# Attention's context split: its lower half moved from two GpSimd operations to one VectorE operation

## The chip, the cores and the metric

The kernel runs on one core of one Trainium2 chip. The metric is the device time of one execution in microseconds (us); lower is better. Engines are named as the profile names them: PE is TensorE (PEld its weight loads), DVE is VectorE, ACT is ScalarE, POOL is GpSimd, SP is SyncE, which issues the DMAs.

## The reference, cut to what matters

A gated cross-attention block followed by a gated channel-mix block, on x and ctx of 64 batches x 256 tokens x 512 features. The context gives keys and values:

```
Q = layernorm(x) @ Wq.T + bq;  K = ctx @ Wk.T + bk;  V = ctx @ Wv.T + bv      # 16 heads of 32
attn = softmax(Q K^T / sqrt(32));  x1 = x + tanh(g0) * ((attn V) @ Wo.T + bo)
out = x1 + tanh(g1) * channel_mix(layernorm(x1))
```

Nothing of the channel mix is touched by the change.

## The kernel before, in words

The attention pass runs first (up to about 2,400 us), the channel mix after it. To keep float32 accuracy, each operand of a product is split into an upper half (rounded to the matmul's format) and a lower half (what the rounding left), and a product is three matmuls: upper x upper, upper x lower, lower x upper. For the context of batch b the split is: `ctx_scale` is a power of two per batch; ACT writes `ctx_hi = ctx_raw * ctx_scale` (L549); POOL multiplies `ctx_raw` by `ctx_scale` in place (L442) and then subtracts `ctx_hi` to give `ctx_lo` (L444). Each of the three comes in two halves of 128 partitions x 512 elements, so four POOL operations a batch.

The work is a software pipeline written out by hand. One step s takes 16 slots k = 0..15, one for each head, and every engine walks the same slots in its own fixed order, held together by semaphores alone. In step s, for different batches:

- PE, slot k: `weighted` (probabilities times values, L937 to L940) of head k-3 of batch s-2 (in slots 0 to 2: heads 13 to 15 of batch s-3), `scores_t` (L915) of head k of batch s-2, `scores` (L956) of some heads of batch s-1, and a quarter of a projection: `keys` (L986 to L988) of batch s in slots 0 to 3, `values` in 4 to 7, `queries` in 8 to 11, `output` (L1028 to L1030) of batch s-3 in 12 to 15. x of batch s is transposed (L976) in slots 1 and 3. `keys` in slot 0 waits for both halves of `ctx_lo`; in slot 2 for `xn_lo` of the first 128 tokens.
- ACT, slot k: two exponentials of head k (`probs_hi` L500, `probs` L507); `context_hi` (L549) for batch s+1 in slots 8 and 11; `normalised` (`x_sb` L554, two operations) for batch s+1 at the end of slot 15.
- POOL, slot k: `probs_lo = probs - probs_hi` (L435) of head k; `bias` (L451) in slots 10 and 14; `var_eps` and `rstd` (L469, L471) of batch s+1 in slot 13; `context_lo` for batch s+1 in slots 9 and 12. `probs` has two buffers, so `probs` of head u waits for `probs_lo` of head u-2.
- DVE: row maxima (L815) in slots 1 to 11, `normalise` (L770, L771, L779) of a pair of heads in each odd slot, `statistics` and `variance` (L823, L827) of batch s+1 in slots 11 and 12, `layer_norm` (`centre`, L831, which needs `rstd` from POOL) at the end of slot 15, `residual` (L665) in slot 14 and in slot 0 of the next step, and the lower halves of the other splits.
- SP: `load_context` of batch s+2 at the start of step s, after both `ctx_lo` halves of batch s are done (they free the `ctx_raw` buffer, of which there are two).

DVE's slots 12 to 15 of a steady step are, in order: `projected_lo` (`parts_q`, L799), `variance` (L827), `context_top` (L735), `max_row` (L845), `normalise`, `residual` (L665), `normalise`, `centre` (L831), and then `residual` of slot 0 and `xn_lo` (L792) of slot 1.

Of the kernel before, what the change touches and what calls it, by code (L numbers as in the profile page):

```python
# [19 lines left out]
P = 128  # L20
# [4 lines left out]
ALU = mybir.AluOpType  # L25
ACT = mybir.ActivationFunctionType
AX = mybir.AxisListType
F32 = mybir.dt.float32
# [6 lines left out]
def attention_pass(nc, psum, early, eye_sb, minus_half, mix_weights, x, ctx_t, g, wq_t, bq, wk_t, bk, wv_t, bv,  # L35
# [3 lines left out]
    B, S, D = x.shape  # L39
    C = D // P  # L40
# [30 lines left out]
    with ExitStack() as scope:  # L71
        def sb(name, shape, dt):
            return scope.enter_context(nc.sbuf_tensor(name, shape, dt))

        def sem(name):
            return scope.enter_context(nc.semaphore(name))


        def over(names):

            with ExitStack() as early:
                return {n: early.enter_context(nc.sbuf_tensor(f"{n}_raw", [P, C, D], F32)) for n in names}

        raw = over("kq")
# [11 lines left out]
        ctx_hi = [sb(f"ctx_hi{i}", [P, C, S], F32R) for i in range(2)]  # L96
        mix_raw |= over(("mix_v",))
        ctx_lo = [sb(f"ctx_lo{i}", [P, C, S], F32R) for i in range(2)]
# [15 lines left out]
        ctx_raw = [sb(f"ctx_raw{i}", [P, C, S], F32) for i in range(2)]  # L114
# [16 lines left out]
        ctx_scale = sb("ctx_scale", [P, 2], F32)  # L131
# [50 lines left out]
        xt_lo = sem("xt_lo")  # L182
        ctx_in = [sem(f"ctx_in{i}") for i in range(2)]
        ctx_hi_ready = sem("ctx_hi_ready")
        ctx_scaled = sem("ctx_scaled")
        ctx_lo_ready = sem("ctx_lo_ready")
        k_psum = sem("k_psum")
        k_hi_ready = sem("k_hi_ready")
# [51 lines left out]
        def run(eng, step):  # L240


            for s in range(-1, FIRST_STEADY):
                step(s, s)
            with eng.Fori(0, (LAST_STEADY - FIRST_STEADY) // 2) as i:
                for j in range(2):
                    step(2 * i + (FIRST_STEADY + j), FIRST_STEADY + j)
            for s in range(LAST_STEADY, B + 4):
                step(s, s)

        def has(n):
            return 0 <= n < B

        def loaded(b, n):

            return DMA_INC // 2 * (b + 2 - n % 2)
# [12 lines left out]
        def mix_quarters(n):  # L269

            def quarter(rows, columns):
                return mix_raw["mix_" + n][:, 2 * rows:2 * rows + 2, columns * D // 2:(columns + 1) * D // 2]
            return quarter
# [11 lines left out]
        def split_mix_lo(n, done):  # L285

            hi, lo = mix_weights["hi"][n], mix_weights["lo"][n]
            if n != "r":
                nc.vector.tensor_tensor(lo[:, :, :], mix_raw["mix_" + n][:, :, :], hi[:, :, :].bitcast(F32),
                                        ALU.subtract).then_inc(done, 1)  # L290
                return
            for (out, src), (upper, _) in zip(receptance_parts(lo), receptance_parts(hi)):
                last = nc.vector.tensor_tensor(out, src, upper.bitcast(F32), ALU.subtract)
            last.then_inc(done, 1)
# [136 lines left out]
        @block.gpsimd  # L431
        def _(pool):
            def probs_rest(b, n, u):
                pool.wait_ge(probs_ready, H * b + u + 1)
                nc.gpsimd.tensor_tensor(probs_lo[u % HALVES][:, :, :], probs[u % 2][:, :, :], probs_hi[u % HALVES][:, :, :],  # L435
                                        ALU.subtract).then_inc(probs_lo_ready, 1)

            def context_lo(b, n, half):
                pool.wait_ge(ctx_hi_ready, 2 * b + half + 1)
                cs = slice(half * C // 2, (half + 1) * C // 2)  # L440
                raw = ctx_raw[n % 2][:, cs, :]
                nc.gpsimd.tensor_tensor(raw, raw, ctx_scale[:, n % 2:n % 2 + 1].unsqueeze(2).to_broadcast([P, C // 2, S]), ALU.mult).then_inc(ctx_scaled, 1)  # L442
                pool.wait_ge(ctx_scaled, 2 * b + half + 1)
                nc.gpsimd.tensor_tensor(ctx_lo[n % 2][:, cs, :], ctx_raw[n % 2][:, cs, :],  # L444
                                        ctx_hi[n % 2][:, cs, :].bitcast(F32), ALU.subtract).then_inc(ctx_lo_ready, 1)

            def bias(b, n, j):
                if n == 0 and j == 0:
                    pool.wait_ge(bias_ready, 2)
                pool.wait_ge(res_in[j], DMA_INC * (b + 1))  # L450
                nc.gpsimd.tensor_tensor(res[j][:, :], res[j][:, :], out_bias[:, :], ALU.add).then_inc(res_biased, 1)  # L451

            def step(s, n):
                if n == 0:
                    pool.wait_ge(w_lo_ready["k"], 1)
                    pool.wait_ge(w_lo_ready["q"], 1)
                    for i, stack in enumerate(k_stack):
                        nc.gpsimd.memset(stack[MROW:SROWS, :, :], -MAX_UNIT).then_inc(minus_rows, 1)
                        pool.wait_ge(minus_rows, i + 1)
                for k in range(H):  # L460
                    if k in (9, 12) and has(n + 1):
                        context_lo(s + 1, n + 1, (k - 9) // 3)
                    if k in (10, 14) and has(n - 3):
                        bias(s - 3, n - 3, (k - 10) // 4)
                    if k == 13 and has(n + 1):
                        if n == -1:
                            pool.wait_ge(consts, 2)
                        pool.wait_ge(ln_step, 2 * T * (s + 2))
                        nc.gpsimd.tensor_tensor(var_eps[:, :], mean_var[:, :, 1], eps[:, :], ALU.add).then_inc(var_ready, 1)  # L469
                        pool.wait_ge(var_ready, s + 2)  # L470
                        nc.gpsimd.tensor_tensor(rstd[:, :], var_eps[:, :], minus_half[:, 0:T], ALU.pow)\  # L471
                            .then_inc(rstd_ready, 1)
                    if has(n - 2):
                        probs_rest(s - 2, n - 2, k)
                if n == B + 1:
                    receptance_sums()

            def receptance_sums():

                quarter = mix_quarters("r")  # L480
                pool.wait_ge(mix_in["r"], DMA_INC)
                pool.wait_ge(st_psum, H * (B - 1))
                for i, a, b in ((1, quarter(0, 1), quarter(0, 0)), (3, quarter(1, 1), quarter(0, 1)),
                                (2, quarter(1, 1), mix_sums[:, 1, :, :]), (0, quarter(1, 0), mix_sums[:, 2, :, :])):
                    if i in (2, 0):
                        pool.wait_ge(mix_summed, 1 if i == 2 else 3)
                    nc.gpsimd.tensor_tensor(mix_sums[:, i, :, :], a, b, ALU.subtract).then_inc(mix_summed, 1)

            run(pool, step)

        @block.scalar
# [127 lines left out]
        def _(dve):  # L619
# [42 lines left out]
            def residual(b, j):  # L662
                dve.wait_ge(o_psum, 2 * b + j + 1)
                dve.wait_ge(res_biased, 2 * b + j + 1)
                nc.vector.tensor_tensor(res[j][:, :], acc[j][:, :], res[j][:, :], ALU.add).then_inc(x1_ready, 1)  # L665
# [44 lines left out]
            def value_bounds(k):  # L710
# [4 lines left out]
                if k == 8:  # L715
# [9 lines left out]
                    dve.wait_ge(bound_step, 16)  # L725
                    nc.vector.reciprocal(v_scale[:, :], v_unit[:, :]).then_inc(bound_step, 1)

            def context_maximum(b, n):
                dve.wait_ge(ctx_in[n % 2], loaded(b, n))
                nc.vector.tensor_reduce(cmax[:, :], ctx_raw[n % 2][:, :, :].rearrange("p c t -> p (c t)"), AX.X, ALU.max,  # L730
                                        apply_absolute_value=True).then_inc(cmax_ready, 1)
# [102 lines left out]
            def step(s, n):  # L834
                for k in range(H):
# [33 lines left out]
                    if (n, k) == (-1, 4):  # L869
                        dve.wait_ge(biases_in, 3 * DMA_INC)  # L870
                        nc.vector.tensor_reduce(fold[:, :], eye_sb[:, :].rearrange("p (i q) -> p q i", q=FOLD), AX.X,
                                                ALU.max).then_inc(fold_ready, 1)
                        context_maximum(0, 0)
                        context_top(0)
                    if k == 9 and has(n + 2):
                        context_maximum(s + 2, n + 2)
# [21 lines left out]
                        mix_weights_ready(n, k)  # L898
                    if k == 14 and has(n - 3):
                        residual(s - 3, 0)  # L900

            run(dve, step)
            dve.wait_ge(mix_ready, 5)

# [850 lines left out]
```

## Time and profile before

| | |
|---|---|
| median of 3 runs | 3552.61 us (3549.45 to 3555.43) |
| the profiled execution: its time, its span | 3551.02 us, 3549.2 us |
| PE busy | 3435.7 us (97% of the span) |
| DVE busy | 2710.8 us (76%) |
| ACT busy | 2634.9 us (74%) |
| POOL busy | 1918.3 us (54%) |
| one steady step of the attention pass (`variance` at 1506.28, then at 1542.74) | 36.46 us |
| attention pass, slices 2 to 27 of 40 | POOL 6 to 7 tenths busy |
| channel mix, slices 28 to 40 | POOL 1 to 2 tenths busy |

The busy time of PE includes modelled ends of pipelined matmuls, so a short wait shows as a longer distance between the starts of two matmuls and often as no idle time at all.

### The profile page before, as it was taken

The numbers are of one execution on the slowest core, as the hardware profiler recorded it, in microseconds if no ns is written. First come the engines' busy times: TensorE is split into PE (matmuls) and PEld (weight loads), VectorE is DVE, ScalarE is ACT, GpSimd is POOL, SyncE is SP. The second block draws the span as 40 slices with busy tenths as digits, with TensorE's granted clock in tenths as the row PEclk, the third lists the DMA queues.
The fourth block names the chain that finished last, engine by engine and source line by source line (L and its number), as shares of the span: only waits on it lengthen the run. The fifth ranks groups of instructions, "written<-read, shape, count | busy, mean of one in ns | idle before, by whom it ended". The sixth has DMA issues, their size and how long they took to land. (4 is left out here: it accounts for less than half of the span.)

```text
span 3549.2 us, 87772 instructions
## 1 busy us (share of the span) xinstructions
PE 3435.7 (97%) x28948; PEld 2924.2 (82%) x28948; DVE 2710.8 (76%) x5995; ACT 2634.9 (74%) x4556; POOL 1918.3 (54%) x1706
## 2 busy tenths in 40 slices
PE   5999999999999999999999999986999999999999
PEld 4788888888888888888888888865888888888888
DVE  6787777778777777878777787766777777777776
ACT  3787877878777787787778778775667676676765
POOL 3677676767767676777767677672221212212122
PEclk9999999999999999999999999997999999999999
DMA  4435444444444444344444435331211212112110
GB/s 136 133 115 144 120 138 124 129 137 114 144 120 140 122 129 137 114 144 121 140 122 130 137 114 144 117 118 54 72 51 67 70 48 71 53 65 71 47 71 36
DMA packets 412463, 377.94 MB, mean 106 GB/s; under 512 B 31858, under 2 KB 326898, under 8 KB 412403
## 3 DMA queue, kind: packets, MB, share of 16 engines
q1 hardware_dynamic: 412402, 377.16, 35.3%
q8 instruction: 36, 0.59, 0.1%
q14 instruction: 25, 0.20, 0.0%
HBM read 242.30 MB, written 134.22 MB: 106 GB/s over the span
## 5 line engine op out<-in xcount | busy, mean ns | idle before, releaser
L435 POOL TENSOR_TENSOR probs_lo<-probs,probs_hi 128x512 f16<-128x512 f32 x1024 | 1182.7, 1163 | 590.1 <-ACT probs L507 589.9
L500 ACT ACTIVATE probs_hi<-bank,exp_scale 128x512 f16<-128x512 f32 x1024 | 703.6, 687 | 247.6 <-PE bank L915 234.6
L507 ACT ACTIVATE probs<-bank,exp_scale 128x512 f32<-128x512 f32 x1024 | 706.8, 690 | 80.0 <-POOL probs_lo L435 80.0
L815 DVE TENSOR_REDUCE row_max<-bank 128x2 f32<-128x512 f32 x1024 | 666.0, 681 | 11.4 <-PE bank L956 8.6
L1310 POOL TENSOR_TENSOR tanh_r<-tanh_r,y_sb 128x512 f32<-128x512 f32 x128 | 174.2, 1393 | 817.5 <-DVE tanh_r L1535 817.5
L956 PE MATMUL bank<-k_stack,q_stack 96*128 96x256 f16 x2048 | 397.5, 276 | 8.2 <-DVE row_max L815 5.9
L915 PE MATMUL bank<-q_stack,k_stack 97*128 97x256 f16 x2048 | 394.9, 274 | 2.4 <-DMA q_stack<-max_row 1.4
L937 PE MATMUL bank<-v_sb,probs_hi 128*128 128x65 f16 x2048 | 320.5, 197 | 37.5 <-POOL probs_lo L435 26.4
L937 PEld LDWEIGHTS bank<-v_sb,probs_hi 128*128 128x128 f16 x2048 | 197.4, 96 | 173.7 <-issue 79.3
L986 PE MATMUL bank<-ctx_hi,wk_hi 128*128 128x256 f32 x1024 | 311.0, 304 | 11.4 <-POOL ctx_lo L444 10.5
L986 PE MATMUL bank<-xn_hi,wq_hi 128*128 128x256 f32 x1024 | 310.3, 303 | 0.1
L940 PE MATMUL bank<-v_sb,probs_hi 128*128 128x65 f16 x2048 | 309.9, 191 | 0.0
L938 PE MATMUL bank<-v_sb,probs_lo 128*128 128x33 f16 x2048 | 300.0, 181 | 0.0
L939 PE MATMUL bank<-v_sb,probs_lo 128*128 128x33 f16 x2048 | 296.3, 178 | 0.0
L987 PE MATMUL bank<-xn_lo,wq_hi 128*128 128x256 f32 x1024 | 289.7, 283 | 0.0
L987 PE MATMUL bank<-ctx_lo,wk_hi 128*128 128x256 f32 x1024 | 288.7, 282 | 0.0
L988 PE MATMUL bank<-ctx_hi,wk_lo 128*128 128x256 f32 x1024 | 288.1, 281 | 0.0
L988 PE MATMUL bank<-xn_hi,wq_lo 128*128 128x256 f32 x1024 | 287.9, 281 | 0.0
L1645 PE MATMUL bank<-fr_hi,mr_hi 128*128 128x256 f32 x896 | 260.2, 290 | 1.3 <-ACT r_first L1350 1.3
L1645 PE MATMUL bank<-fr_hi,mr_lo 128*128 128x256 f32 x896 | 252.3, 282 | 0.0
L1645 PE MATMUL bank<-fr_lo,mr_hi 128*128 128x256 f32 x896 | 252.0, 281 | 0.0
L956 PEld LDWEIGHTS bank<-k_stack,q_stack 96*128 96x128 f16 x2048 | 158.7, 98 | 103.5 <-DVE row_max L815 40.1
(178 smaller groups left out, 10939.8 us busy)
## 6 DMA issues: line engine op xcount, KB each, us to landing
k_stack<-parts_dram SPq DMA_DIRECT2D x384, 128.0 KB, 2.8
q_stack<-parts_dram SPq DMA_DIRECT2D x384, 128.0 KB, 2.9
ctx_raw<-in_ctx_t SPq DMA_DIRECT2D x64, 512.0 KB, 4.3
x_sb<-in_x SPq DMA_DIRECT2D x128, 256.0 KB, 3.2
parts_dram<-parts_k SPq DMA_DIRECT2D x128, 256.0 KB, 3.0
parts_dram<-parts_q SPq DMA_DIRECT2D x128, 256.0 KB, 2.5
res<-in_x SPq DMA_DIRECT2D x128, 256.0 KB, 2.8
x_dram<-res SPq DMA_DIRECT2D x128, 256.0 KB, 2.9
```

The lines of the kernel that those rows point to most:

```text
L435: nc.gpsimd.tensor_tensor(probs_lo[u % HALVES][:, :, :], probs[u % 2][:, :, :], probs_hi[u % HALVES][:, :, :], ALU.subtract).then_inc(prob ...
L500: nc.scalar.activation(probs_hi[u % HALVES][:, :, :].rearrange("p a t -> p (a t)"), st_bank[u % 2][:, :], ACT.Exp, scale=exp_scale[:, n % ...
L507: nc.scalar.activation(probs[u % 2][:, :, :].rearrange("p a t -> p (a t)"), st_bank[u % 2][:, :], ACT.Exp, scale=exp_scale[:, n % 2:n % 2 ...
L815: nc.vector.tensor_reduce(row_max[:, u, :], s_bank[u % 2][:, :].rearrange("p (j t) -> p j t", j=T), AX.X, ALU.max).then_inc(max_ready, 1)
L915: last = nc.tensor.matmul(st_bank[u % 2][:, t * S:(t + 1) * S], k_stack[n % 2][0:SROWS, u, t * P:(t + 1) * P], q_stack[n % 2][0:SROWS, u, ...
L937: nc.tensor.matmul(out, probs_hi[u % HALVES][:, 0, cols], v[0], start=True, stop=False)
L940: last = nc.tensor.matmul(out, probs_hi[u % HALVES][:, 1, cols], v[1], start=False, stop=True)
L956: last = nc.tensor.matmul(s_bank[u % 2][:, j * S:(j + 1) * S], q_stack[n % 2][0:KROWS, u, j * P:(j + 1) * P], k_stack[n % 2][0:KROWS, u, : ...
L986: nc.tensor.matmul(out, w_hi[w][:, i, cols], act_hi[:, i, :], start=(i == 0), stop=False)
L987: nc.tensor.matmul(out, w_hi[w][:, i, cols], act_lo[:, i, :], start=False, stop=False)
L988: last = nc.tensor.matmul(out, w_lo[w][:, i, cols], act_hi[:, i, :], start=False, stop=(i == C - 1))
L1645: last = nc.tensor.matmul(bank[:, j, :], left, right["r"][:, RIGHT[i], f, :], start=(fresh and j == f == k == 0), stop=(j == f == 1 and k ...
```

## The change

`ctx_lo` is written by one DVE operation for each half, which computes `ctx_raw * ctx_scale - ctx_hi`; `ctx_raw` is no longer scaled in place, and the semaphore between POOL's two operations goes. The operations stand in DVE's slots 13 and 14 of the step before the batch's own, at the end of the slot: after `normalise` in slot 13 and after `residual` in slot 14. POOL's slots 9 and 12 keep only `probs_lo`.

```
@@ POOL
-            def context_lo(b, n, half):
-                pool.wait_ge(ctx_hi_ready, 2 * b + half + 1)
-                cs = slice(half * C // 2, (half + 1) * C // 2)
-                raw = ctx_raw[n % 2][:, cs, :]
-                nc.gpsimd.tensor_tensor(raw, raw, ctx_scale[:, n % 2:n % 2 + 1].unsqueeze(2).to_broadcast([P, C // 2, S]), ALU.mult).then_inc(ctx_scaled, 1)
-                pool.wait_ge(ctx_scaled, 2 * b + half + 1)
-                nc.gpsimd.tensor_tensor(ctx_lo[n % 2][:, cs, :], ctx_raw[n % 2][:, cs, :],
-                                        ctx_hi[n % 2][:, cs, :].bitcast(F32), ALU.subtract).then_inc(ctx_lo_ready, 1)
@@ POOL, step
-                    if k in (9, 12) and has(n + 1):
-                        context_lo(s + 1, n + 1, (k - 9) // 3)
@@ DVE
+            def context_lo(b, n, half):
+                dve.wait_ge(ctx_hi_ready, 2 * b + half + 1)
+                cs = slice(half * C // 2, (half + 1) * C // 2)
+                nc.vector.scalar_tensor_tensor(out=ctx_lo[n % 2][:, cs, :], in0=ctx_raw[n % 2][:, cs, :],
+                                               scalar=ctx_scale[:, n % 2:n % 2 + 1],
+                                               in1=ctx_hi[n % 2][:, cs, :].bitcast(F32), op0=ALU.mult,
+                                               op1=ALU.subtract).then_inc(ctx_lo_ready, 1)
@@ DVE, step, the last entry of the slot
+                    if k in (13, 14) and has(n + 1):
+                        context_lo(s + 1, n + 1, k - 13)
```

## Rows read from the trace of the kernel before

**Rows 1.** Window, its us, busy of PE, PEld, DVE, ACT, POOL; PEclk; DMA.

```profile
200.00:2300.00 2100.00, 2075.54 (x20355) 1753.72 (x20355) 1651.57 (x4025) 1676.59 (x2932) 1505.10 (x1377) 1.00 0.44 129
```

**Rows 2.** What L937 (PE and PEld) waited for, 200 to 2300 us: total us, times.

```profile
  POOL probs_lo L435: 72.7, 184
```

**Rows 3.** Timeline of PE around one step's end: start us, duration us, engine, line.

```profile
1506.42 0.40 PE L1030 MATMUL bank<-wo_hi,o_lo 128*128 128x512 f32 x1
1506.66 0.20 PE L937 MATMUL bank<-v_sb,probs_hi 128*128 128x65 f16 x1
...
1508.27 0.40 PE L1030 MATMUL bank<-wo_hi,o_lo 128*128 128x512 f32 x1
1508.72 0.19 PE L937 MATMUL bank<-v_sb,probs_hi 128*128 128x65 f16 x1
...
1510.31 0.40 PE L1030 MATMUL bank<-wo_hi,o_lo 128*128 128x512 f32 x1
1510.71 0.20 PE L937 MATMUL bank<-v_sb,probs_hi 128*128 128x65 f16 x1
...
1512.34 0.28 PE L987 MATMUL bank<-ctx_lo,wk_hi 128*128 128x256 f32 x1
1512.46 0.28 PE L988 MATMUL bank<-ctx_hi,wk_lo 128*128 128x256 f32 x1
1513.07 0.20 PE L937 MATMUL bank<-v_sb,probs_hi 128*128 128x65 f16 x1 [0.34 <-POOL probs_lo L435]
...
1516.20 0.36 PE L986 MATMUL bank<-ctx_hi,wk_hi 128*128 128x256 f32 x1
```

**Rows 4.** Timeline of POOL over the same stretch.

```profile
1506.16 1.29 POOL L444 TENSOR_TENSOR ctx_lo<-ctx_raw,ctx_hi 128x512 fp32r<-128x512 f32 x1
1507.42 1.15 POOL L435 TENSOR_TENSOR probs_lo<-probs,probs_hi 128x512 f16<-128x512 f32 x1
1508.54 0.19 POOL L469 TENSOR_TENSOR var_eps_a<-mean_var_a,eps_a 128x2 f32<-128x2 f32 x1
1508.80 0.71 POOL L471 TENSOR_TENSOR rstd_a<-var_eps_a,minus_half 128x2 f32<-128x2 f32 x1
1509.48 1.17 POOL L435 TENSOR_TENSOR probs_lo<-probs,probs_hi 128x512 f16<-128x512 f32 x1
1510.60 1.28 POOL L451 TENSOR_TENSOR res<-res,out_bias 128x512 f32<-128x512 f32 x1
```

**Rows 5.** Timeline of ACT over the same stretch.

```profile
1504.46 0.71 ACT L507 ACTIVATE probs<-bank,exp_scale 128x512 f32<-128x512 f32 x1
...
1510.68 0.69 ACT L507 ACTIVATE probs<-bank,exp_scale 128x512 f32<-128x512 f32 x1 [0.64 <-POOL probs_lo L435]
1511.27 1.51 ACT L554 ACTIVATE x_sb<-x_sb,centre_a,rstd_a 128x512 f32<-128x512 f32 x2
```

**Rows 6.** Timeline of DVE over the same stretch.

```profile
1506.28 0.24 DVE L827 BATCH_NORM_AGGREGATE mean_var_a<-stats_a 128x2 f32<-128x6 f32 x2
...
1506.77 0.16 DVE L770 RECIPROCAL inv_sum<-bank 128x4 f32<-128x4 f32 x1
...
1507.49 0.68 DVE L665 TENSOR_TENSOR res<-bank,res 128x512 f32<-128x512 f32 x1
...
1509.55 1.12 DVE L831 SCALAR_TENSOR_TENSOR centre_a<-mean_var_a,rstd_a 128x2 f32<-128x2 f32 x1 [0.64 <-POOL rstd_a L471]
...
1515.03 0.69 DVE L792 TENSOR_TENSOR xn_lo<-bank,xn_hi 128x512 fp32r<-128x512 f32 x1 [2.35 <-ACT xn_hi L515]
```

**Rows 7.** Timeline of DVE in the ramp: two splits of weights.

```profile
21.78 3.01 DVE L265 SCALAR_TENSOR_TENSOR wk_lo<-k_raw,wk_hi 128x2048 fp32r<-128x2048 f32 x1
...
26.96 2.35 DVE L265 SCALAR_TENSOR_TENSOR wq_lo<-q_raw,q_scale,wq_hi 128x2048 fp32r<-128x2048 f32 x1
```

**Rows 8.** Timeline of POOL in the ramp, beside the first of them.

```profile
21.61 1.03 POOL L442 TENSOR_TENSOR ctx_raw<-ctx_raw,ctx_scale 128x512 f32<-128x512 f32 x1
22.71 3.19 POOL L444 TENSOR_TENSOR ctx_lo<-ctx_raw,ctx_hi 128x512 fp32r<-128x512 f32 x1
```

More of the change, by code:

```diff
@@ L184, in attention_pass @@
         ctx_hi_ready = sem("ctx_hi_ready")
-        ctx_scaled = sem("ctx_scaled")
         ctx_lo_ready = sem("ctx_lo_ready")
```

## The prediction

> **What bounds the kernel now.** I read busy time by window first, then the waits, then the timelines of one step's end. In the steady attention pass PE is busy 2075.5 of 2100 us at a granted clock of 1.00, POOL 1505 and DVE 1652 [rows 1]. So PE sets the pace, and an edit on POOL or DVE can only pay by what PE waits for them. The reader is to see that there is such a wait: PE and its weight loads wait 72.7 us on `probs_lo` from POOL, 184 times in some 57 steps, about three times a step [rows 2] (the two queues overlap, so this is an upper figure, 1.27 us a step).
>
> How large it is for PE is read from the distance between starts. From the last matmul of `output` to the next L937 takes 0.24 us undisturbed (1506.42 to 1506.66), but 0.45 before slot 15 (0.21 too long) and 0.40 before slot 0 (0.16). Before slot 1 the distance is 0.61 us where the matmuls ahead of it run 0.12 apart (0.49 too long) [rows 3]. Together 0.86 us a step, all three ended by POOL: `probs_lo` of head 12 ends at 1508.57 and PE goes on at 1508.72; that of head 13 ends at 1510.65 and PE goes on at 1510.71 [rows 3, 4]. The profile also shows why POOL is late: head 12's probabilities were there at 1505.17 (1504.46 + 0.71) [rows 5], while POOL was at `ctx_lo` until 1507.45 and began `probs_lo` at 1507.42 [rows 4], 2.2 us late.
>
> **What is removed.** Two multiplications of 1.03 us [rows 8] and two subtractions of 1.29 us [rows 4]: 4.6 us of POOL a step, in slots 9 and 12, just ahead of the three stalls. The bias and `rstd` remain in slots 10, 13 and 14.
>
> **What is added.** Two DVE operations of 128x512. The same operation on 128x2048 from SBUF takes 2.35 us when POOL is silent [rows 7], a quarter of it is 0.59; a subtraction of 128x512 takes 0.69 [rows 6]. I take 0.75 each, a little over both. That is 1.5 us on an engine that idles 21% of a step of 36.5 us [rows 1], 7.8 us, but it stands ahead of `centre`, and from there runs a chain: `centre`, `x_sb` on ACT, transposes, `xn_hi`, `xn_lo`, `keys` of slot 2. `xn_lo` ends at 1515.72 (1515.03 + 0.69) and `keys` start at 1516.20 [rows 3, 6]: 0.48 us of slack, and PE wants to come 0.86 earlier.
>
> **Contention.** The new operation reads two tensors from SBUF, and the rows show what that means beside POOL. `wk_lo` took 3.01 us, while `wq_lo` of the same size took 2.35 [rows 7]: it began 0.17 us into a POOL multiplication ending at 22.64, so it really started 3.01 - 2.35 = 0.66 us late, at 22.44. POOL's subtraction behind it took 3.19 instead of 1.29 [rows 4, 8] and really started at 24.61, when `wk_lo` ended at 24.79. `centre`, two values a row, takes 1.12 us, from 0.07 us behind the start of a `probs_lo` to 0.02 us behind its end [rows 4, 6]. So such a DVE operation and a POOL operation exclude each other, whichever waits gets in before the next of the other, and the handover comes 0.14 to 0.20 us before the recorded end (0.14 if `centre` alone takes 0.16, the duration of a small operation such as the reciprocal [rows 6]).
>
> The Trainium skill, "SBUF — State Buffer", section "SBUF: two separate sides", says the same against this change: VectorE with two SBUF inputs and a GpSimd operation that reads SBUF hold one port pair exclusively, and the loser blocks fully for the whole instruction. The trace agrees on the exclusion (1.12 us for two values) but not on the last 0.14 to 0.20 us; what the full block would give is the first rival.
>
> **Step by step after the change** (clock of the old rows; PE's later starts shift by what it gains). `variance` ends at 1506.52. POOL has done head 12 by 1506.33 and waits for it. From `var_eps` to POOL's next operation are 0.94 us [rows 4], and a semaphore takes about 0.04 (`rstd` ends at 1509.51, `centre` starts at 1509.55): POOL asks for `probs_lo` of head 13 at 1507.50. DVE reaches the first `ctx_lo` at 1507.49 [rows 6], while `rstd` still runs, so it is first in line. Then: first `ctx_lo` 1507.49 to 1508.24; head 13 on POOL from 1508.06 to 1509.23; DVE's `residual` meanwhile to 1508.8; second `ctx_lo` from 1509.03 to 1509.78; bias from 1509.60 to 1510.88; DVE's `normalise` (0.72, the distance 1506.77 to 1507.49) to 1510.4; `centre` from 1510.74 to 1510.90. `x_sb` starts at 1510.94, not 1511.27 (ACT's last exponential is done by then: 1510.68 less its wait of 0.64, plus 0.69, is 1510.73 [rows 5]). So the chain comes 0.33 us earlier and lets `keys` of slot 2 start at 1515.72 - 0.33 + 0.04 = 1515.43; PE without stalls would be there at 1516.20 - 0.86 = 1515.34. Gain: 0.77 us a step.
>
> The other customers: `keys` of slot 0 needs the second `ctx_lo`, ready 1509.78, and comes after the L937 of slot 0, at 1510.34 (1510.71 - 0.37) or later. Head 14's `probs_lo` runs 1510.9 to 1512.05, wanted at 1512.21 (1513.07 - 0.86). The context load waits for `ctx_lo`, 2.3 us later than before, but is wanted only in the next step's slot 9, some 25 us on: no cost. The row maxima stand in slots 1 to 11, no new operation among them.
>
> **The sum.** Steps 3 to 62 have all of it: 60 x 0.77 = 46 us. In the ramp the first `keys` wait for `ctx_lo`, done at 25.90 [rows 8]; now `wk_lo` runs 2.35 us undisturbed between the two `ctx_lo`, done about 0.5 us earlier. The channel mix changes by nothing. 3551.0 - 46.5 = 3504.5; the median of the runs stands 1.6 us above the profiled execution, so about 3505 us. With no contention it would be 60 x 0.86, 3501.
>
> **Rivals.**
> 1. *The exclusion is complete, the handover at the recorded end.* Each of the four handovers ahead of `centre` then comes 0.14 to 0.20 later, and `x_sb` starts at about 1511.67 (+0.40 on before): `keys` at 1516.16, gain about 0: 3550. Halfway (handovers of 0.10) it is 0.4 us a step, 3527. For it: it is how the skill's rule reads. Against: the two durations of the ramp. Halfway or so 0.20, none 0.06.
> 2. *POOL goes first, slower.* If head 13 starts before the first `ctx_lo` asks (margin 0.01 to 0.05 us), the first `ctx_lo` runs 1508.5 to 1509.25, bias 1509.1 to 1510.35, the second 1510.15 to 1510.9, head 14 to 1511.9, `centre` to 1511.9: `x_sb` 0.65 us later than before, `keys` of slot 2 at 1516.41 instead of 1516.20. 60 x 0.21 = +13 us: 3565. It decides when POOL beats DVE by those hundredths; against it is that `rstd` still holds the way when DVE asks. 0.10.
> 3. *The operation is slow.* At 1.3 us each, the same walk puts `x_sb` at 1512.04 (+0.77) and `keys` at 1516.53: +0.33 us a step, 3572. Against: 1.15 ns an element for 2048 of the same kind [rows 7]. 0.04. The Trainium skill, "Vector Engine (DVE) Microarchitecture Reference", "7. Points that are easy to get wrong", has this operation with two SBUF sources that are not bf16 at half throughput; the trace does not show it.
>
> **How the numbers follow.** The forecast has 0.60, its own range 3493 to 3516 (0.6 to 0.95 us a step). With the halfway case that is 0.80, so the range reaches from 3491 to 3540. A measurement of this kernel tells about 0.2%, 7 us, from no change: faster 0.80; same 0.06 (rival 1 in full); slower 0.14 (rivals 2 and 3).
>
> **What would show it.** L442 and L444 gone from POOL; the new DVE line at 0.75 us when free, the first of a pair near that and the second near 1.0 (it asks at 1508.74); POOL's head 13 and the bias of slot 14 longer than 1.17 and 1.28 by up to 0.6; L937's wait on `probs_lo` from 72.7 to under 15 us; step 36.5 to about 35.7 us; a new small wait of L986 on `xn_lo`. It is wrong if `centre` ends later than before relative to `variance` (4.15 us), or if PE waits for `ctx_lo` or `x_sb`.

## The result and the profile after

The changed kernel takes 3518.19 us (median of 5 runs, 3515.86 to 3519.81) against 3552.61 us before (median of 5): ratio 0.9902, 95% interval 0.9887 to 0.9916. That is 34 us faster, where 47.6 were predicted (3505): the direction is right, the size 0.72 of the forecast. The time lies inside the wide range of the prediction (3491 to 3540), but 2 us above the range that it gave for its own forecast (3493 to 3516). The profiled span is 3516.4 us, 32.8 less than before.

First the busy time of 200 to 2300 us after the change (columns as in [rows 1]), and what L935 waited for, which is L937 of before ([rows 2]; after the change PE's and DVE's line numbers are 2 to 4 lower).

```profile
200.00:2300.00 2100.00, 2099.28 (x20724) 1781.42 (x20723) 1734.22 (x4207) 1691.59 (x2986) 1332.89 (x1171) 1.00 0.46 132
```

```profile
  POOL probs_lo L434: 15.8, 58
```

PE is busy 2099.3 of 2100 us, POOL 172 us less, DVE 83 us more; PE's waits for `probs_lo` fell from 72.7 to 15.8 us. Where the 32.8 us are is read from the transposes of the row maxima, one in each step. Timeline of PE before, the 1st, 2nd, 4th, 61st and last of them:

```profile
83.02 0.29 PE L963 MATMUL bank<-eye_sb,row_max 128*32 128x128 f32 x1 [0.78 <-DVE row_max L815]
115.16 0.29 PE L963 MATMUL bank<-eye_sb,row_max 128*32 128x128 f32 x1
...
189.95 0.27 PE L963 MATMUL bank<-eye_sb,row_max 128*32 128x128 f32 x1
...
2271.58 0.27 PE L963 MATMUL bank<-eye_sb,row_max 128*32 128x128 f32 x1
...
2375.37 0.41 PE L963 MATMUL bank<-eye_sb,row_max 128*32 128x128 f32 x1
```

and the same five after:

```profile
83.65 0.29 PE L961 MATMUL bank<-eye_sb,row_max 128*32 128x128 f32 x1 [0.79 <-DVE row_max L811]
120.40 0.28 PE L961 MATMUL bank<-eye_sb,row_max 128*32 128x128 f32 x1
...
194.82 0.27 PE L961 MATMUL bank<-eye_sb,row_max 128*32 128x128 f32 x1
...
2239.14 0.27 PE L961 MATMUL bank<-eye_sb,row_max 128*32 128x128 f32 x1
...
2340.77 0.41 PE L961 MATMUL bank<-eye_sb,row_max 128*32 128x128 f32 x1
```

Fifty-seven steps lie between the 4th and the 61st: 36.52 us each before, 35.86 after, so -0.66 a step and -37.3 together; the last three give -2.2. Up to the 4th the changed kernel is 4.9 us *later*, nearly all of it between the 1st and the 2nd (36.75 instead of 32.14 us). The stretch behind the last is 1.8 us longer, at a granted clock of 0.79 instead of 0.81 over its first 125 us. 4.9 - 37.3 - 2.2 + 1.8 = -32.8.

One step's end after the change, first DVE (answers to [rows 6]):

```profile
1487.54 0.24 DVE L823 BATCH_NORM_AGGREGATE mean_var_a<-stats_a 128x2 f32<-128x6 f32 x2
...
1488.75 0.74 DVE L719 SCALAR_TENSOR_TENSOR ctx_lo<-ctx_raw,ctx_scale,ctx_hi 128x512 fp32r<-128x512 f32 x1
...
1490.01 1.06 DVE L719 SCALAR_TENSOR_TENSOR ctx_lo<-ctx_raw,ctx_scale,ctx_hi 128x512 fp32r<-128x512 f32 x1
...
1491.72 0.52 DVE L827 SCALAR_TENSOR_TENSOR centre_a<-mean_var_a,rstd_a 128x2 f32<-128x2 f32 x1
...
1496.04 0.69 DVE L788 TENSOR_TENSOR xn_lo<-bank,xn_hi 128x512 fp32r<-128x512 f32 x1 [3.02 <-ACT xn_hi L503]
```

then POOL (answers to [rows 4]):

```profile
1488.13 0.71 POOL L459 TENSOR_TENSOR rstd_a<-var_eps_a,minus_half 128x2 f32<-128x2 f32 x1
1488.81 1.71 POOL L434 TENSOR_TENSOR probs_lo<-probs,probs_hi 128x512 f16<-128x512 f32 x1
1490.47 1.75 POOL L441 TENSOR_TENSOR res<-res,out_bias 128x512 f32<-128x512 f32 x1
1492.18 2.28 POOL L434 TENSOR_TENSOR probs_lo<-probs,probs_hi 128x512 f16<-128x512 f32 x2
```

and ACT and PE (answers to [rows 5] and [rows 3]):

```profile
1492.27 1.52 ACT L542 ACTIVATE x_sb<-x_sb,centre_a,rstd_a 128x512 f32<-128x512 f32 x2 [0.59 <-DVE centre_a L827]
```

```profile
1491.37 0.40 PE L1028 MATMUL bank<-wo_hi,o_lo 128*128 128x512 f32 x1
1491.61 0.21 PE L935 MATMUL bank<-v_sb,probs_hi 128*128 128x65 f16 x1
...
1493.33 0.28 PE L986 MATMUL bank<-ctx_hi,wk_lo 128*128 128x256 f32 x1
1493.45 0.20 PE L935 MATMUL bank<-v_sb,probs_hi 128*128 128x65 f16 x1
...
1496.44 0.38 PE L954 MATMUL bank<-k_stack,q_stack 96*128 96x256 f16 x2
1496.78 0.39 PE L984 MATMUL bank<-ctx_hi,wk_hi 128*128 128x256 f32 x1
```

The stalls of L937 are gone: the distance is 0.24 us before slots 15 and 0, where it was 0.45 and 0.40, and 0.12 before slot 1, where it was 0.61. A new one stands before `keys` of slot 2: `xn_lo` ends at 1496.73 and L984 starts at 1496.78, 0.34 us behind L954, 0.20 more than the 0.14 between the same two in slot 1 before the change (1513.96 and 1514.10). The waits list it over 200 to 2300 us, beside ACT's wait for `centre`:

```profile
ACT x_sb L542 <- DVE centre_a L827: 34.3, 58, 0.6
PEld bank L984 <- DVE xn_lo L788: 14.3, 58, 0.2
```

(Columns: total us, times, the longest.) The table below counts from the end of `variance` (V) and gives the length of a step as the distance of the maxima's transposes.

### The profile page after: what moved, and what is told of

It is laid out like the page before. It is cut to its first block and busy times, and to the rows that moved or that the text cites. A ratio compares the mean times of both kernels' runs of the same rounds, so it can differ in the third digit from the quotient of the medians.

```text
span 3516.4 us, 87586 instructions
## 1 busy us (share of the span) xinstructions
PE 3425.4 (97%) x28948; PEld 2924.2 (83%) x28948; DVE 2773.5 (79%) x6123; ACT 2617.6 (74%) x4556; POOL 1693.9 (48%) x1450
## 5 line engine op out<-in xcount | busy, mean ns | idle before, releaser
L434 POOL TENSOR_TENSOR probs_lo<-probs,probs_hi 128x512 f16<-128x512 f32 x1024 | 1218.3, 1193 | 820.4 <-ACT probs L495 820.2
L954 PE MATMUL bank<-k_stack,q_stack 96*128 96x256 f16 x2048 | 397.0, 275 | 6.8 <-DVE row_max L811 5.9
L935 PE MATMUL bank<-v_sb,probs_hi 128*128 128x65 f16 x2048 | 321.6, 197 | 12.3 <-POOL probs_lo L434 4.9
L984 PE MATMUL bank<-ctx_hi,wk_hi 128*128 128x256 f32 x1024 | 312.8, 305 | 17.2 <-DVE ctx_lo L719 15.4
L984 PE MATMUL bank<-xn_hi,wq_hi 128*128 128x256 f32 x1024 | 310.6, 303 | 0.1
L935 PEld LDWEIGHTS bank<-v_sb,probs_hi 128*128 128x128 f16 x2048 | 197.3, 96 | 121.1 <-issue 70.4
L937 PE MATMUL bank<-v_sb,probs_lo 128*128 128x33 f16 x2048 | 296.5, 178 | 0.0
L788 DVE TENSOR_TENSOR xn_lo<-bank,xn_hi 128x512 fp32r<-128x512 f32 x128 | 88.6, 692 | 220.4 <-ACT xn_hi L503 220.4
```

The lines of the kernel that those rows point to most:

```text
L935: nc.tensor.matmul(out, probs_hi[u % HALVES][:, 0, cols], v[0], start=True, stop=False)
L954: last = nc.tensor.matmul(s_bank[u % 2][:, j * S:(j + 1) * S], q_stack[n % 2][0:KROWS, u, j * P:(j + 1) * P], k_stack[n % 2][0:KROWS, u, : ...
L984: nc.tensor.matmul(out, w_hi[w][:, i, cols], act_hi[:, i, :], start=(i == 0), stop=False)
```

## The experiments

Nine runs were made, each beside the kernel before on the same chip; the medians are of 4 or 5 executions. Seven of them are in the table, e8 and e9 are the changed kernel and e4 once more. "Step" is the mean over 56 steady steps of the profiled execution, the times behind V are those of one steady step (before the change the steps alternate a little: in the one of [rows 4 to 6] `centre` ends at 4.15 and `x_sb` starts at 4.75).

| | median us | ratio to before (95%) | step us | centre ends, V + | x_sb starts, V + | keys, slot 2, V + |
|---|---|---|---|---|---|---|
| before | 3552 to 3554 | | 36.52 | 4.22 | 4.83 | 9.73 |
| changed | 3518.19 | 0.9902 (0.9887 to 0.9916) | 35.87 | 4.45 | 4.48 | 8.99 |
| e1 no ctx_lo work | 3499.05 | 0.9846 (0.9833 to 0.9860) | 35.60 | 3.46 | 3.78 | 8.78 |
| e2 one SBUF input | 3523.67 | 0.9915 (0.9902 to 0.9929) | 36.01 | 4.59 | 4.62 | 9.14 |
| e3 both engines | 3596.64 | 1.0127 (1.0111 to 1.0142) | 37.26 | 4.95 | 5.55 | 10.50 |
| e4 first batches on POOL | 3513.62 | 0.9893 (0.9878 to 0.9908) | 35.86 | 4.45 | 4.49 | 9.01 |
| e5 bias earlier | 3509.42 | 0.9878 (0.9863 to 0.9893) | 35.75 | 4.32 | 4.36 | 8.87 |
| e6 centre earlier | 3531.36 | 0.9935 (0.9922 to 0.9949) | 36.03 | 2.75 | 3.78 | 9.28 |
| e7 half on each engine | 3498.26 | 0.9842 (0.9828 to 0.9855) | 35.60 | 4.00 | 4.04 | 8.78 |

**e1: POOL relieved, nothing on DVE.** Edit, in DVE's `context_lo`:

```
+                if n >= 2:
+                    nc.vector.memset(ctx_lo[n % 2][:, half * C // 2, 0:1].bitcast(F32), 0.0).then_inc(ctx_lo_ready, 1)
+                    return
```

> From batch 2 on, ctx_lo is not computed: a memset of one column by DVE stands in its place, so POOL is relieved and DVE pays nothing. Theory A (what the change gained is POOL's relief, and what is missing of the 0.86 us a step is the longer way of DVE to centre, x_sb and xn_lo, for which keys in slot 2 now wait 0.2 us): the step falls from 35.86 to about 35.67 us, L984 (keys) no longer waits for xn_lo, about 3507 us (11 below the changed kernel). Rival B (35.86 us is PE's own pace, and the 0.86 was read too large): the step stays at 35.86 and the time at 3518. The ramp is as in the changed kernel in both.

Measured: 3499.05 us, step 35.60. That is theory A, with more gain than it gave (35.67 and 3507). The relief is worth 0.92 us a step, a little more than the 0.86 read from the three stalls, and `keys` of slot 2 start 0.21 us earlier than in the changed kernel. So 0.27 us a step is what DVE's two operations cost, on an engine that idled a fifth of its time before the change. Of these, 0.21 stand before `keys` of slot 2; by the mean starts of the steady steps in the two traces, the other 0.06 come behind them, at the transposes of x in slot 3, for a reason that no run looked for. The `centre` of e1 (1.14 us for two values) still waits out a whole POOL operation. Of the 19 us to the changed kernel, 2.9 lie ahead of the 4th transpose, where no difference was expected.

**e2: the same duration, without the exclusion.** Edit:

```
+                if n >= 4:
+                    nc.vector.bn_stats(idle_stats[:, n % 2, half, :],
+                                       ctx_raw[n % 2][:, cs, :].rearrange("p c t -> p (c t)")).then_inc(ctx_lo_ready, 1)
+                    return
```

> From batch 4 on, ctx_lo is not computed: a bn_stats of the same 128x512 elements (0.68 us, one SBUF input) stands in its place on DVE, so its duration stays and its exclusion with POOL goes. Theory A1 (the exclusion of ctx_lo makes the chain late: the second ctx_lo waits 0.3 us): centre ends 0.2 to 0.3 us earlier against variance, the step falls to about 35.67, 3507 us. Theory A2 (centre is itself an operation with two SBUF inputs and ends when the POOL operation that it meets ends; without the exclusion of ctx_lo POOL is simply one operation further on when centre asks): centre ends 4.4 to 4.6 us after variance as now (4.46), the step stays within 0.1 of 35.86, 3513 to 3523 us.

Measured: 3523.67 us, step 36.01: not faster than the changed kernel (the intervals overlap, but its step is 0.14 us longer, and the two profiles of the changed kernel agree on theirs, 35.87 and 35.87), although no operation in the place of the split shuts POOL out or waits. Theory A1 is out; A2 has `centre` right, and its step and time are a little above what it gave (35.96 and 3523 at the most). Timelines of DVE and of POOL:

```profile
1454.44 0.24 DVE L829 BATCH_NORM_AGGREGATE mean_var_a<-stats_a 128x2 f32<-128x6 f32 x2
...
1456.84 0.68 DVE L722 BATCH_NORM_STATS2 idle_stats<-ctx_raw 128x6 f32<-128x512 f32 x1
...
1458.17 1.10 DVE L833 SCALAR_TENSOR_TENSOR centre_a<-mean_var_a,rstd_a 128x2 f32<-128x2 f32 x1
```

```profile
1455.72 1.17 POOL L436 TENSOR_TENSOR probs_lo<-probs,probs_hi 128x512 f16<-128x512 f32 x1
1456.84 1.29 POOL L443 TENSOR_TENSOR res<-res,out_bias 128x512 f32<-128x512 f32 x1
1458.09 2.29 POOL L436 TENSOR_TENSOR probs_lo<-probs,probs_hi 128x512 f16<-128x512 f32 x2
```

The operations that stand in for the split take 0.68 us each and do not wait. But `centre` asks at 1458.17, 0.08 us behind the start of the next `probs_lo`, and gets in when that ends. In the changed kernel it asks 0.45 us later and ends 0.14 us earlier, because the exclusion has also moved POOL's boundaries: there the bias ends at V + 4.44 and lets `centre` in, here it has ended at V + 3.45, just before `centre` asks. What counts is at which boundary of POOL `centre` is served, and where that boundary lies.

**e3: the price without the relief.** Edit to the kernel before (its POOL operations stay):

```
+            def context_again(b, n, half):
+                dve.wait_ge(ctx_hi_ready, 2 * b + half + 1)
+                cs = slice(half * C // 2, (half + 1) * C // 2)
+                nc.vector.scalar_tensor_tensor(out=spare[:, cs, :], in0=ctx_hi[(n + 1) % 2][:, cs, :].bitcast(F32),
+                                               scalar=ctx_scale[:, n % 2:n % 2 + 1],
+                                               in1=ctx_hi[n % 2][:, cs, :].bitcast(F32), op0=ALU.mult,
+                                               op1=ALU.subtract).then_inc(again, 1)
+                    if k in (13, 14) and has(n + 1) and n >= 3:
+                        context_again(s + 1, n + 1, k - 13)
```

> The kernel before with its four POOL operations kept, and for batches 4 to 63 two DVE operations of the new kind (two SBUF inputs, 128x512, result unused) in slots 13 and 14 beside them: the price of the DVE side without POOL's relief. Theory A: each shuts POOL out once for about 0.55 us just where POOL is late by 2 us, and the second stands ahead of centre: 0.5 to 1.5 us a step, 3582 to 3640 us. Rival (DVE's 7.8 us of idle time a step hide them): 3552 us.

Measured: 3596.64 us, +0.74 us a step. The same two operations cost nearly three times as much beside a POOL that is late as beside one that is not. The first waits out head 12's `probs_lo` and then holds up the chain of `rstd` and head 13. DVE, then POOL:

```profile
1496.83 1.69 DVE L734 SCALAR_TENSOR_TENSOR spare<-ctx_hi,ctx_scale 128x512 fp32r<-128x512 f32 x1
```

```profile
1496.81 1.16 POOL L438 TENSOR_TENSOR probs_lo<-probs,probs_hi 128x512 f16<-128x512 f32 x1
1497.93 0.64 POOL L472 TENSOR_TENSOR var_eps_a<-mean_var_a,eps_a 128x2 f32<-128x2 f32 x1
1498.65 0.71 POOL L474 TENSOR_TENSOR rstd_a<-var_eps_a,minus_half 128x2 f32<-128x2 f32 x1
1499.33 1.46 POOL L438 TENSOR_TENSOR probs_lo<-probs,probs_hi 128x512 f16<-128x512 f32 x1
```

**e4: the first steps.** Edit to the changed kernel: POOL's `context_lo` is back for batches 1 to 3 alone (`RAMP = range(1, 4)`).

```
+                    if k in (9, 12) and n + 1 in RAMP:
+                        context_lo(s + 1, n + 1, (k - 9) // 3)
...
-                    if k in (13, 14) and has(n + 1):
+                    if k in (13, 14) and has(n + 1) and n + 1 not in RAMP:
```

> The changed kernel, but the context of batches 1 to 3 is still split by POOL's four operations in slots 9 and 12. Theory: the changed kernel lost 4.9 us in its first steps (keys of batch 2 wait 6.9 us for ctx_lo, which DVE gives only behind its waits of slots 12 and 13, while POOL was free): about 4 to 5 us below the changed kernel, 3513 to 3514 us, steps of the steady part unchanged at 35.86. Rival (the ramp is late for something else, PE's slower clock or the weights): 3518.

Measured: 3513.62 us, 4.6 below the changed kernel, but the two intervals overlap. So both ran again on one chip.

> The changed kernel once more, beside the next one on the same chip: about 3518 us, steps of 35.86 us, and between the first and the second transpose of the row maxima (L961) 34 to 37 us, where the kernels with POOL's split in the first steps take 31.5 to 33.

> Batches 1 to 3 on POOL once more, on the same chip as the changed kernel. Theory (DVE gives ctx_lo of batch 2 late, PE stands still in the second step): 3 to 5 us below the changed kernel, all of it between the first and the second transpose of the row maxima. Rival (the 4.6 us between the medians of the first pair came from different chips and from PE's clock in the first 100 us): no difference beyond 2 us.

Measured: 3520.80 us (0.9905, 0.9889 to 0.9922) and 3514.08 us (0.9891, 0.9875 to 0.9908); every run of the one (3515.69 at the least) is above every run of the other (3515.31 at the most). The 6.7 us between the medians are more than the 3 to 5 that the theory gave. In the profiled executions the one is 9.3 us longer. From the first to the second transpose they take 36.9 and 32.2 us, the 4.7 us that the theory claims. That this is all of it is not so: the first transpose stands at 87.56 and 81.71 us. A part of it is the same loss one step earlier: the first `keys` of batch 1 wait 6.90 us for `ctx_lo` in e8 and 5.10 in e9 (6.91 in the first profile of the changed kernel, 5.08 before the change; this is the 6.9 us that the expectation of e4 ascribes to batch 2). The rest stays open, for the changed kernel's own two profiles differ by 3.9 us there (83.65 and 87.56). On the distance of the first two transposes all kernels agree: 31.5 to 32.8 us between the first two transposes in those where POOL splits batch 2 (before, e3, e4, e7, e9), 34.4 to 36.9 in those where DVE does (changed, e1, e2, e5, e6, e8). Timeline of PE in the changed kernel, where batches 1 and 2 begin:

```profile
48.60 0.58 PE L984 MATMUL bank<-ctx_hi,wk_hi 128*128 128x256 f32 x1 [6.91 <-DVE ctx_lo L719]
...
83.78 0.18 PE L1086 MATMUL bank<-fold,cmax 128*128 128x32 bf16 x1
87.55 0.58 PE L984 MATMUL bank<-ctx_hi,wk_hi 128*128 128x256 f32 x1 [3.60 <-DVE ctx_lo L719]
87.93 0.42 PE L985 MATMUL bank<-ctx_lo,wk_hi 128*128 128x256 f32 x1
```

the first of these before the change:

```profile
47.07 0.58 PE L986 MATMUL bank<-ctx_hi,wk_hi 128*128 128x256 f32 x1 [5.08 <-POOL ctx_lo L444]
```

and the second in e9:

```profile
81.71 0.29 PE L974 MATMUL bank<-eye_sb,row_max 128*32 128x128 f32 x1 [0.78 <-DVE row_max L824]
81.86 0.36 PE L997 MATMUL bank<-ctx_hi,wk_hi 128*128 128x256 f32 x1
82.06 0.28 PE L998 MATMUL bank<-ctx_lo,wk_hi 128*128 128x256 f32 x1
```

For batch 2, ACT had both halves of `ctx_hi` by 78.75 us, but DVE comes to `ctx_lo` at 86.11, behind the maxima, statistics and `variance`. PE stands still for 3.6 us, and the matmuls behind that take 0.42 us instead of 0.28: it comes back at the lower of its two clock levels (granted clock 0.50 from 88 to 92 us; from 84 to 120 us 0.86, before the change 0.95).

**e5: the bias out of the way.** Edit, on POOL:

```
-                    if k in (10, 14) and has(n - 3):
-                        bias(s - 3, n - 3, (k - 10) // 4)
+                    if k in (10, 12) and has(n - 3):
+                        bias(s - 3, n - 3, (k - 10) // 2)
```

> The changed kernel with POOL's second bias (1.28 us) in slot 12 instead of 14, where POOL is idle before head 12. Theory A (centre ends when the POOL operation that it meets ends, so its time is set by POOL's boundaries): the second ctx_lo ends at 3.27 us after variance as before, POOL then runs head 14's probs_lo from 3.1 to 4.27, centre ends at 4.3 instead of 4.46, x_sb starts at 4.33 instead of 4.48, keys wait 0.06 instead of 0.21: step 35.72, about 3510 us. Rival (DVE's own work ahead of centre sets its time, asked for at 3.94 and 0.1 long): it ends at 4.46 as now, 3518.

Measured: 3509.42 us, step 35.75. `centre` asks at V + 3.93, as in the changed kernel, and ends at V + 4.32, where POOL's boundary now lies. DVE's own work is unchanged, so it is the boundary that sets its end.

**e6: centre ahead of the second half.** Edit, on DVE (and none in slot 15 for those steps):

```
+                    if k == 14 and n >= 3 and has(n + 1):
+                        layer_norm(s + 1)
                     if k in (13, 14) and has(n + 1):
                         context_lo(s + 1, n + 1, k - 13)
```

> The changed kernel with centre (L827) ahead of the second ctx_lo in slot 14. Theory A (the way over centre is what PE waits for): centre ends at about 2.75 us after variance, x_sb follows ACT's last exponential at 3.8. Then the second ctx_lo decides: if it gets in ahead of POOL's bias, it ends at 3.4 and the step falls to 35.6, 3503 us; if the bias, which has waited longer, goes first, it ends at 4.5, after keys of slot 0 want it (4.19), and the step is 35.9 to 36.0, 3520 to 3526 us, with the wait moved from keys of slot 2 to keys of slot 0. Rival (order on DVE does not matter): 3518 with the wait in slot 2.

Measured: 3531.36 us, step 36.03, the second branch of theory A, though 5 us above the time that it gave. Timelines of DVE, of POOL and of PE:

```profile
1462.55 0.52 DVE L827 SCALAR_TENSOR_TENSOR centre_a<-mean_var_a,rstd_a 128x2 f32<-128x2 f32 x1
1462.99 1.86 DVE L719 SCALAR_TENSOR_TENSOR ctx_lo<-ctx_raw,ctx_scale,ctx_hi 128x512 fp32r<-128x512 f32 x1
```

```profile
1461.36 1.70 POOL L434 TENSOR_TENSOR probs_lo<-probs,probs_hi 128x512 f16<-128x512 f32 x1
1463.01 1.29 POOL L441 TENSOR_TENSOR res<-res,out_bias 128x512 f32<-128x512 f32 x1
```

```profile
1464.98 0.38 PE L986 MATMUL bank<-ctx_hi,wk_hi 128*128 128x256 f32 x1 [0.22 <-DVE ctx_lo L719]
```

`centre` is through 1.7 us earlier and ACT no longer waits for it, but the second `ctx_lo` comes to stand behind the bias, and `keys` of slot 0 wait for it (at V + 4.66 instead of 4.19).

**e7: one half on each engine.** Edit (with e4's for batches 1 to 3):

```
+                    if (k in (9, 12) and n + 1 in RAMP) or (k == 9 and n + 1 > 3 and has(n + 1)):   # POOL
+                        context_lo(s + 1, n + 1, (k - 9) // 3)
...
+                    if k == 13 and n + 1 > 3 and has(n + 1):                                        # DVE
+                        context_lo(s + 1, n + 1, 1)
```

> The first half of ctx_lo on POOL in slot 9 as before, the second by one DVE operation in slot 13, nothing in slots 12 and 14; batches 1 to 3 on POOL in both halves. Theory: POOL has idle time in slots 10 to 12 to make up 2.3 us, so no probs_lo is late; on DVE centre asks at 2.9 to 3.0 us after variance and ends at about 4.0, x_sb starts at 4.05, keys of slot 2 find xn_lo ready: step 35.6, ramp as with batches 1 to 3 on POOL, 3498 us (20 below the changed kernel). Rival (POOL's 2.3 us in slot 9 are carried to slots 13 to 15): the three stalls of L935 come back in part, 3505 to 3520.

Measured: 3498.26 us, step 35.60: 55 us (1.6%) below the kernel before and 20 below the changed one, and level with e1, which does none of this work in the steady steps. POOL carries 2.3 us in slot 9 without making a `probs_lo` late, and with one operation fewer on DVE `centre` asks at V + 2.96. It is served at the end of the bias, as in the changed kernel; but with no second `ctx_lo` to shut it out, the bias takes 1.29 us instead of 1.75 and ends at V + 3.99 instead of 4.44. DVE, then POOL:

```profile
1440.53 0.74 DVE L732 SCALAR_TENSOR_TENSOR ctx_lo<-ctx_raw,ctx_scale,ctx_hi 128x512 fp32r<-128x512 f32 x1
...
1442.52 1.04 DVE L840 SCALAR_TENSOR_TENSOR centre_a<-mean_var_a,rstd_a 128x2 f32<-128x2 f32 x1
```

```profile
1442.26 1.29 POOL L452 TENSOR_TENSOR res<-res,out_bias 128x512 f32<-128x512 f32 x1
1443.51 2.29 POOL L436 TENSOR_TENSOR probs_lo<-probs,probs_hi 128x512 f16<-128x512 f32 x2
```

## Why the prediction was right, and where it was off

**The bound and the relief: right.** PE set the pace and its three waits for `probs_lo` were what could be had. The step says 0.92 us (e1), the reading of starts in one step's end 0.86.

**The walk behind the change: right to a tenth.** Against V it forecast and the profile shows: first `ctx_lo` at 0.97 (0.97), 0.75 us long (0.74, median of all 0.746); head 13's `probs_lo` done at 2.71 (2.74); second `ctx_lo` done at 3.26 (3.29); bias done at 4.36 (4.44); `centre` done at 4.38 (4.46); `x_sb` begun at 4.42 (4.49). DVE was first at the handover that rival 2 hung on. The stall that would remain was named: `keys` of slot 2 wait for `xn_lo`. Its size was off: forecast 0.09 us, measured 0.21, and 0.27 by the end of the step (e1 against the changed kernel). So the gain of a step was taken as 0.86 - 0.09 = 0.77 and is 0.92 - 0.27, rounded 0.66: over 60 steps 6.6 us of the 13.7 that the profiled executions lack (46.5 forecast, 32.8 measured).

**The ramp: wrong.** The term "done about 0.5 us earlier" looked at the first batch alone, and there it held: DVE's second half ended at 25.30 us, POOL's at 25.90. The step that failed is that later batches of the ramp were given nothing. PE's wait for `ctx_lo` went from 5.08 to 6.91 us for batch 1 and from none to 3.60 for batch 2. For batch 2 the change moves the split from an engine that was idle to one whose program order has it behind the last maxima, `statistics` and `variance`, and `keys` of batch 2 stand right at the start of step 2, with no exponentials or `output` ahead of them to cover it. Cost: 4.9 us instead of -0.5, that is 5.4 of the missing 13.7 (e4, e8, e9). The remaining 1.8 us lie behind the last transpose, where PE's granted clock was a little lower. No experiment was made on that, and it need not come from the change: the same stretch takes 1175.6 us in e4 and 1177.5 in e9, which are one kernel.

**The contention: right in its parts, wrong in its sum.** "With no contention it would be 60 x 0.86" does not hold if only `ctx_lo` is free of it: e2 is no faster than the changed kernel. The exclusion that is left is that of `centre`, which stands there before and after the change. No run takes it away, so what it costs as a whole is not shown; e5, which moves POOL's boundary and leaves DVE alone, moves the end of `centre` by 0.13 us and the step by 0.12. Of the kernels run, those with the DVE operations away (e1) or one of them back on POOL (e7) have the full relief.

**The sign to watch: badly chosen.** I wrote that the prediction would be wrong if `centre` ended later than 4.15 us behind V, while the walk itself had it at 4.38. It ends at 4.46, and the kernel is faster all the same: before, `x_sb` could not start at 4.15 either, as ACT was held up by POOL until 4.75. The start of `x_sb` (4.75 before, 4.49 after) was the thing to watch. The other half of that sign, PE waiting for `ctx_lo`, did come, in the ramp (6.91 and 3.60 us), and it was what the forecast had left out. Of the other signs, PE's wait for `probs_lo` fell to 15.8 us and not below 15. The rest is no stall of PE: e1, at a step of 35.60, has 16.8 us of it, and in both it is a weight load of 0.27 us idle once a step, at L935 of slot 14, which follows the matmul ahead of it by the undisturbed 0.24 us (1487.67 to 1487.91).

**The range: in part luck.** The forecast's own range, 3493 to 3516, missed 3518.19. The time is inside the stated range only because that was widened for a handover halfway, and the handovers came as forecast, not halfway. The gain of a step, 0.66, is inside the 0.6 to 0.95 that the forecast's range stood for; the ramp carried the time out of it.

**The rivals.** A handover only at the recorded end (gain 0) did not happen: POOL's `probs_lo` beside the first `ctx_lo` took 1.71 us, 0.54 longer, from 1488.81 to 1490.52. Less its usual 1.16 us it really started at 1489.36, 0.13 us before the recorded end of `ctx_lo` (1489.49). POOL first did not happen at that place in the changed kernel; it was seen in e6, between the second `ctx_lo` and the bias. The slow operation did not come either (0.746 us for 512 elements; `o_lo`, the same operation with one tensor from PSUM, takes 0.75).

## What to carry to other kernels

Before work moves from one engine to another with time to spare, walk the operations behind it in order up to the next result that the bounding engine waits for: here two operations of 0.75 us on an engine with 21% idle cost 0.27 us a step beside a relieved POOL and 0.74 beside a late one. Where VectorE and GpSimd shut each other out, as here, look for the small operation with two SBUF inputs on the way to the bound: `centre` took up to 1.14 us for two values, a whole operation of the other engine, and moving it or its neighbours by some tenths of a microsecond decided at which boundary it got in and where that boundary lay. Check the first steps apart from the steady ones: an engine that is busy in the steady state may be the idle one there.

## What the runs showed that was not expected

When both engines come to their operations within hundredths of a microsecond, one of them goes first and the recorded starts nearly tell which. In the changed kernel DVE asks for the first `ctx_lo` at 1488.75, 0.06 us ahead of POOL's `probs_lo`, and takes 0.74; in e3 POOL starts at 1496.81, 0.02 us ahead of DVE, and DVE takes 1.69. But in e6 the recorded start of DVE's `ctx_lo` is 0.02 us ahead of POOL's bias (1462.99 and 1463.01), and POOL goes first. The steady steps of each of these traces all fall the same way: DVE first where its record starts 0.06 us ahead, POOL first where it starts 0.02 us ahead, level or behind. What decides between them is not shown. And removing an exclusion can cost time: e2, without it, has `centre` 0.14 us later than the kernel with it.
